# Two cross-attention layers: projections in halves, the context's transposes kept, bias rows moved to GpSimd

## The edit

K, V, Q and FC pieces are done in two steps in neighbouring units and PJ in three (`STEPS`; three short ones stay whole). The halves of K are those of its contraction, the others halves of the output. The unit tables and the units that have two chunks are new. The context is transposed raw, once per batch: block 2 transposes it for layer 0, stores the result in DRAM (`scr_ctxt`), and the later block that prepares layer 1 for the same batch reads it back instead of transposing. For layer 0 the mean is taken out of the weights (piece C, once), and GpSimd multiplies the transposed tiles with a row of reciprocal deviations, which is spread over the partitions through DRAM (`scr_rstd`). The first product of WO, a row of ones times the bias row, is gone: GpSimd adds the bias to `xin` and to the kept copy of `x1`. The norm of layer 1's queries is done one block earlier (`post == 0` in place of `prep == 1`). The transposes of maxima (MX) stand at the end of a unit, no longer between the two halves of scores.

```diff
+STEPS = {"K": 2, "V": 2, "Q": 2, "FC": 2, "PJ": 3}
+SHORT = (("K", 0, 3), ("K", 1, 3), ("V", 6))
...
+    2: {5: ("WO", 0), 7: ("WO", 1), 16: ("XT",), 19: ("Q",),
+        **tiles_at("T", 0, 1, 2, 3, 4, 6, 8), **k_at(11, 13, 15, 17, 21, 24, 27, 29),
+        **tiles_at("V", 31, 34, 37, 40, 43, 46, 47)},
+    3: {4: ("XT",), 5: ("WO", 0), 6: ("WO", 1), 10: ("HT",), 15: ("Q",), **k_at(1, 3, 8, 13, 17, 21, 28, 29),
+        **tiles_at("FC", 12, 19, 26, 33), **tiles_at("V", 24, 31, 37, 39, 47, 50, 34), **tiles_at("PJ", 42, 45)},
...
+            def store_turned(blk, k):
+                js, cs = turned_part(k)
+                hold(sp, misc_saved, blk.misc(("T", NT // 2)) + 1)
+                sp.dma_start(scr_ctxt[blk.prep_b][:, js, :, cs], ctxt[:, js, :, cs]).then_inc(turned_out, 16)
...
+            def spread_rstd(b, pj_done):
+                hold(sp, ctx_rstd, b + 1)
...
+                hold(sp, rstd_out, 32 * b)
+                hold(sp, misc_ready, pj_done)
...
+                sp.dma_start(rstd_bc, scr_rstd.unsqueeze(0).broadcast_to([P, S])).then_inc(rstd_in, 16)
...
+                        if blk.n0 == 2 and u == TURNED_LOAD_AT + CTX_STEP * k:
+                            hold(sp, scores_ready, 104 * n + 2 * u)
+                            load_turned(blk, blk.prep_b - 1, k)
...
+                    if loads_ctx(blk) and u == UNITS - 2:
+                        spread_rstd(next_prep_b(blk), blk.pieces_through(u))
...
+            def scale_turned(blk, k):
+                if k == 0:
+                    pool.wait_ge(rstd_in, 16 * blk.prep_b)
+                pool.wait_ge(misc_saved, blk.misc(("T", k)) + 1)
...
+                pool.tensor_tensor(ctxs[:, js, :, 0:w], ctxt[:, js, :, 0:w],
+                                   rstd_bc[:, P * js.start:P * js.start + w * nj].rearrange(
+                                       "p (j s) -> p j s", j=nj).unsqueeze(2).broadcast_to([P, nj, CH, w]),
+                                   ALU.mult).then_inc(ctx_scaled, 1)
...
-                    for c in range(CH):
-                        rhs = ctxt[:, 4 * ck:4 * ck + 4, c, :] if ck < 3 else ctxt[:, NT - 1, c, 0:LAST]
+                    for c in halves:
+                        rhs = src[:, 4 * ck:4 * ck + 4, c, :] if ck < 3 else src[:, NT - 1, c, 0:LAST]
...
-                    mm4(res[:, 0:D], ones_row[0:1, :], bias_row[0:1, blk.post, :], start=True, stop=False)
                     for k in range(NG // 2):
                         ins = mm4(res[:, 0:D], o_t[:, k, P * t:P * t + P], wo[blk.post][:, 2 * k, :],
-                                  start=False, stop=(k == NG // 2 - 1))
+                                  start=(k == 0), stop=(k == NG // 2 - 1))
...
-                        if piece and piece[0] == "MX":
-                            do_piece(blk, piece)
                         if cs:
                             chunk(blk, *cs[0])
                         scores(blk, u, 1)
                         if len(cs) > 1:
                             chunk(blk, *cs[1])
-                        if piece and piece[0] != "MX":
-                            do_piece(blk, piece)
+                        if u in blk.steps:
+                            do_piece(blk, *blk.steps[u])
```

More of the change, by code:

```diff
@@ L109, in __init__ @@
         self.attends = 0 <= n0 < 16
-        at = {}
+        at = dict(enumerate(FIRST)) if n0 < 0 else dict(AT.get(n0, {}))
         if self.attends:
+            assert not set(at) & set(MAXIMA_AT)
             at.update({u: m for u, m in MAXIMA_AT.items() if n0 < 15 or m[1] < NG})
[L113 to L120, removed]
         self.pieces = [at[u] for u in sorted(at)]
         self.at = {u: at[u] for u in sorted(at)}
+        self.steps = {}
+        for u, p in self.at.items():
+            n = STEPS.get(p[0], 1) if self.attends and p not in SHORT else 1
+            for k in range(n):
+                assert u - n + 1 + k not in self.steps
+                self.steps[u - n + 1 + k] = (p, k, n)
+        assert [p for _, (p, k, n) in sorted(self.steps.items()) if k == n - 1] == list(self.at.values())
         self.misc0 = 0
@@ L134, in outstanding @@
             return 0
-        saver = [{"K": 0, "Q": 0, "WO": 0, "PJ": 0, "MX": 0, "XT": 1, "HT": 1, "S": 0}.get(p[0], 2) for p in self.pieces]
+        saver = [{"K": 0, "Q": 0, "WO": 0, "PJ": 0, "MX": 0, "XT": 1, "HT": 1}.get(p[0], 2) for p in self.pieces]
         at = n = self.pieces.index(piece)
@@ L139, in outstanding, with pieces_through, turned_loads @@
         return min(at - n, 2)
+    def pieces_through(self, u):
+        return self.misc0 + sum(v <= u for v in self.at)
+    def turned_loads(self):
+        return 7 if self.n0 == 14 else self.i + 1
     def group(self, g):
@@ L364, in build @@
         ctx_normed = sem("ctx_normed")
+        ctx_scaled = sem("ctx_scaled")
+        rstd_out = sem("rstd_out")
+        rstd_in = sem("rstd_in")
+        turned_out = sem("turned_out")
+        turned_in = sem("turned_in")
         ln_stats = [sem(f"ln_stats{k}") for k in range(2)]
@@ L411, in next_ctx, with ctx_loads, loads_ctx, outputs_before @@
         def next_ctx(blk):
[L413 to L416, removed]
+            return {-1: 1, 0: 0, 1: 2, 3: blk.i + 3}[blk.n0]
+        def ctx_loads(blk):
+            return {-1: 1, 0: 2, 1: 4, 3: blk.i + 5}[blk.n0]
+        def loads_ctx(blk):
+            return blk.n0 == 1 or blk.n0 == 3 and blk.i < LOOPS - 1
         def next_prep_b(blk):
             return blk.i + (2 if blk.n0 == 1 else 3)
+        def outputs_before(blk):
+            return max(blk.n - 2, 0) // 2
+        def ctx_of(blk):
+            return ctxs if blk.prep == 0 and blk.attends else ctxt
         def ctx_load(sp, blk_b, k):
@@ L441, in fetch_queries, with turned_part @@
                              ).then_inc(first_q_in if blk.n0 < 0 and k == 0 else q_in[k], 16)
+        def turned_part(k):
+            if k == CTX_PARTS:
+                return slice(NT - 1, NT), slice(0, LAST)
+            w = (NT - 1) // CTX_PARTS
+            return slice(w * k, w * k + w), slice(0, P)
         @block.sync
@@ L552, in maxima_move, with load_turned @@
                              scr_max[slot].rearrange("(k a) t -> k (a t)", k=3)).then_inc(max_in, 16)
+            def store_turned(blk, k):
+                js, cs = turned_part(k)
+                hold(sp, misc_saved, blk.misc(("T", NT // 2)) + 1)
+                sp.dma_start(scr_ctxt[blk.prep_b][:, js, :, cs], ctxt[:, js, :, cs]).then_inc(turned_out, 16)
+            def load_turned(blk, blk_b, k):
+                js, cs = turned_part(k)
+                if k == 0 and blk.n0 == 2:
+                    hold(sp, turned_out, 16 * (CTX_PARTS + 1) * blk.prep_b)
+                    hold(sp, ctx_scaled, 7 * blk.prep_b)
+                if k == 0 and blk.n0 == 14:
+                    hold(sp, misc_ready, blk.misc0)
+                sp.dma_start(ctxt[:, js, :, cs], scr_ctxt[blk_b][:, js, :, cs]).then_inc(turned_in, 16)
+            def spread_rstd(b, pj_done):
+                hold(sp, ctx_rstd, b + 1)
+                with nc.allow_non_contiguous_dma(reason="a vector from columns"):
+                    sp.dma_start(scr_rstd[0:FULL].rearrange("(j p) -> p j", p=P), rstd[:, 0:NT - 1]
+                                 ).then_inc(rstd_out, 16)
+                    sp.dma_start(scr_rstd[FULL:S].unsqueeze(1), rstd[0:LAST, NT - 1:NT]).then_inc(rstd_out, 16)
+                hold(sp, rstd_out, 32 * b)
+                hold(sp, misc_ready, pj_done)
+                if b > 1:
+                    hold(sp, ctx_scaled, 7 * (b - 1))
+                sp.dma_start(rstd_bc, scr_rstd.unsqueeze(0).broadcast_to([P, S])).then_inc(rstd_in, 16)
             def visit(blk):
                 n = blk.n
+                if blk.n0 == 1:
+                    sp.wait_ge(misc_ready, blk.misc0)
+                    for k in range(CTX_PARTS + 1):
+                        ctx_load(sp, 0, k)
+                if blk.n0 == 14:
+                    for k in range(CTX_PARTS + 1):
+                        load_turned(blk, blk.prep_b, k)
                 if 0 <= blk.n0 < 16:
@@ L566, in visit @@
                     kind = piece[0] if piece else None
+                    if kind == "MX":
+                        maxima_move(blk, piece[1])
                     if kind in ("K", "Q"):
                         split_out(blk, piece)
+                    if blk.n0 in (0, 2) and piece == ("T", NT // 2):
+                        for k in range(CTX_PARTS + 1):
+                            store_turned(blk, k)
                     if piece == ("WO", 1) and blk.post == 0 and blk.prep == 0:
@@ L572, in visit @@
                                      ).then_inc(x_in, 16)
[L573 to L577, removed]
+                    if kind == "MX" and blk.n0 < 0:
+                        for k in range(CTX_PARTS + 1):
+                            ctx_load(sp, 1, k)
                     for k in range(CTX_PARTS + 1):
```

(96 more changed lines are left out.)

100 lines of the change are left out of this document (57 added, 43 removed), and 9 rows, old and new, of tables (PREP0_AT, PREP0_FIRST_AT, PREP1_AT).

## The program it belongs to

```python
# layer 0: the context is normed, the queries are not
a = layer_norm(ctx, gamma, beta)
Q, K, V = x @ Wq.T, a @ Wk.T, a @ Wv.T
x = x + tanh(gate) * (softmax(Q K^T * scale, mask) V) @ Wo.T

# layer 1: the queries are normed, the context is not
q = layer_norm(x, ln1_w, ln1_b) @ q_w + q_b
k, v = ctx @ k_w + k_b, ctx @ v_w + v_b
hidden = (softmax(q k^T * scale, mask) v) @ cproj_w + cproj_b + x
y = gelu(layer_norm(hidden, ln2_w, ln2_b) @ fc_w + fc_b)      # 256 -> 1024
return hidden + y @ proj_w + proj_b
```

## The kernel as it stood

| what | value |
|---|---|
| median of 3 runs | 1911.11 us (1907.91 to 1917.55) |
| the profiled execution | 1905.82 us |
| its span | 1904.0 us, granted TensorE clock 0.980 |
| VectorE, ScalarE, GpSimd busy | 69%, 66%, 24% |
| chain that ended last | PE 74%, DVE 12%, ACT 4%, DMA 3% |
| DMA | 179.10 MB, mean 94 GB/s |

### Profiler output for the unedited kernel

How to read it: one execution, slowest core, us unless ns; L and a number is a source line. 1 busy time by engine, 2 the same in 40 slices (tenths; PEclk the granted TensorE clock), 3 DMA queues, 4 the chain that set the end, 5 groups by cost and what they waited for, 6 DMA issues and landing times.

```text
span 1904.0 us, 82610 instructions
## 1 busy us (share of the span) xinstructions
PE 1791.4 (94%) x37060; PEld 1159.8 (61%) x37060; DVE 1321.4 (69%) x2293; ACT 1247.9 (66%) x2271; POOL 466.3 (24%) x505
## 2 busy tenths in 40 slices
PE   6789999999999999999899998999999999999996
PEld 5346656665766657666576665766566655766653
DVE  4677777767677776777667677676767767677752
ACT  3157767676577765777667676677666766576783
POOL 3041014104241043311432024310334104211030
PEclk8699999999999999999999999999999999999998
DMA  7615353353314343253432534235242353314200
GB/s 192 152 42 129 89 140 73 84 138 96 101 50 110 102 118 79 65 127 86 114 97 63 128 91 115 67 84 138 73 119 51 87 128 97 100 42 115 65 3 12
DMA packets 149814, 179.10 MB, mean 94 GB/s; under 512 B 35924, under 2 KB 113789, under 8 KB 149461
## 3 DMA queue, kind: packets, MB, share of 16 engines
q1 hardware_dynamic: 147125, 170.73, 34.4%
q10 hardware_dynamic: 2144, 2.90, 0.6%
q0 software_dynamic: 192, 0.20, 0.1%
HBM read 125.33 MB, written 48.16 MB: 91 GB/s over the span
## 4 chain that ended last, share of the span: by engine, by line
PE 74%; DVE 12%; ACT 4%; DMA 3%; POOL 2%; issue 2%; SPq 2%; ACTq 0%; POOLq 0%
PE p_misc L1209 24%; PE p_mx L1209 15%; PE p_sc L1209 15%; PE p_acc L1262 15%; DVE maxes L939 6%; PE p_misc L1283 3%; DVE rest L1027 2%; ACT parts L781 2%; DMA scr_max<-max_rows 2%; DVE parts L1038 1%; ACT z L814 1%; DMA scr_k<-parts 1%; POOL ctxn L637 1%; DVE st L981 1%; PE p_mx L1199 1%
## 5 line engine op out<-in xcount | busy, mean ns | idle before, releaser
L939 DVE TENSOR_REDUCE maxes<-p_mx 128x1 f32<-128x802 f32 x1024 | 983.3, 984 | 276.0 <-PE p_mx L1209 272.3
L836 ACT ACTIVATE prob<-p_sc 128x512 f32<-128x512 f32 (+1 forms) x1664 | 961.1, 598 | 236.7 <-PE p_sc L1209 214.8
L1209 PE MATMUL p_sc<-qst,kst 100*32 100x256 bf16 x13056 | 710.4, 274 | 11.0 <-DMA qst<-scr_max 7.0
L1209 PE MATMUL p_mx<-kst,qst 97*32 97x401 bf16 x8192 | 582.0, 341 | 26.6 <-DVE maxes L939 25.2
L1209 PEld LDWEIGHTS p_sc<-qst,kst 100*32 100x32 bf16 x13056 | 404.7, 97 | 274.6 <-ACT prob L836 70.1
L1262 PE MATMUL p_acc<-prob,vals 128*17 128x256 f32 x6656 | 544.0, 382 | 0.3 <-ACT prob L836 0.3
L1209 PEld LDWEIGHTS p_mx<-kst,qst 97*32 97x32 bf16 x8192 | 241.1, 96 | 63.2 <-DVE maxes L939 54.1
L670 POOL TENSOR_TENSOR parts<-rest,parts 128x512 bf16<-128x512 f32 (+1 forms) x141 | 137.6, 976 | 550.6 <-DVE parts L1038 550.6
L1262 PEld LDWEIGHTS p_acc<-prob,vals 128*17 128x17 f32 x6656 | 197.3, 97 | 107.0 <-issue 65.0
L1209 PE MATMUL p_misc<-ctxt,wk 128*32 128x512 f32 (+1 forms) x1952 | 190.9, 502 | 8.4 <-ACT z L814 7.3
L1209 PE MATMUL p_misc<-wv,ctxt 128*32 128x256 f32 (+1 forms) x3060 | 192.3, 379 | 0.0
(11 more groups left out here) (161 smaller groups left out, 1099.9 us busy)
## 6 DMA issues: line engine op xcount, KB each, us to landing
kst<-scr_k SPq DMA_DIRECT2D x384, 200.1 KB
scr_k<-parts SPq DMA_DIRECT2D x95, 384.0 KB, 3.2
ctxn<-in_ctx_dram SPq DMA_DIRECT2D x64, 384.0 KB
qst<-scr_q SPq DMA_DIRECT2D x378, 32.0 KB, 2.9
scr_q<-parts SPq DMA_DIRECT2D x15, 384.0 KB, 2.9
xin<-in_x_dram SPq DMA_DIRECT2D x8, 256.0 KB, 2.8
out_dram<-y SPq DMA_DIRECT2D x8, 256.0 KB, 2.0
scr_k<-parts SPq DMA_DIRECT2D x31, 48.8 KB, 2.5
```

Source lines behind the costliest of these rows:

```text
L836: act.activation(prob[0:rows, u % 2, 2 * half:2 * half + 2, :].rearrange("p h t -> p (h t)"), p_sc[0:rows, half, :], ACT.Exp).then_inc(exp ...
L939: dve.tensor_reduce(maxes[:, c:c + 1], p_mx[:, c % 2, :, 0:CW], AX.XY, ALU.max).then_inc(chunk_done, 1)
L1209: ins = mm(into[r0:r1, :], weights[:, r0:r1], moving, start=start, stop=stop)
```

## Timing with the edit

The kernel now needs 3.2% more time.

The kernel became slower: 1970.86 us (1966.49 to 1977.32, 4 runs) against 1909.51 us before (4 runs), a ratio of 1.0317 with an interval of 1.0271 to 1.0363. 1851 us was forecast.

What follows compares the result with a forecast made beforehand. TensorE, busy for 1791.4 of 1904.0 us, was taken to bound the kernel; 36 us of its work and 24 us of its waits made 60 us, 1911 - 60 = 1851 us, range 1818 to 1884 us.

Steps and rivals of the forecast that it cites:

- halves that were to give 24 us: Projections done in halves: exponentials and maxima come at a steadier pace, saving 24 of TensorE's 60 us of mid-kernel waits.
- the 36 us for work taken from TensorE: Layer 1 transposing in seven blocks (29 us) and WO's bias products (19.7 us) leave TensorE; 36 us of that saved.
- The discount of a quarter for groups that overlap: TensorE's groups overlap, so perhaps three quarters of the 48 us of removed group time are its own, 36 us.
- The stored data ride on queues with room to spare: Stored transposes go over DMA queues moving 94 GB/s on average; no cost was put in the sum for them.
- GpSimd's wait for the row: At block starts GpSimd awaits the deviations, delaying sums' division, maxima, chunks: 5 us in 14 blocks, 70 us; slower, chance 0.08.

## Afterwards

### Why the prediction was wrong

**The main cause.** The kernel took 1971 us in place of 1910 mainly because seven stores to DRAM put a row of 1601 reciprocal deviations there in pieces of 4 bytes. Some 4.5 to 6.6 us behind each of them ScalarE stood still for 2.9 to 4.3 us, because the semaphore counts by which TensorE reports finished work came late (up to 5.0 us for scores, at most 0.44 before the change). TensorE stood still for 1.3 to 3.0 us, at five of the seven stores in the middle of a group of matmuls, ahead of one that waits for no semaphore, and its granted clock was at the lower level for 3.4 us or more afterwards. With the same numbers stored as 128 rows of 52 bytes, and nothing else changed but the order in which they are read, the kernel took 1917.6 us, 1.0013 of before. With the 4-byte store alone added to the kernel before, and nothing reading it, that kernel took 1963.5 us, 1.0255 of before (1.0222 to 1.0289). Done alone this one transfer costs 47 us, and undoing it gives 53 (60 if each kernel is set against the kernel before run beside it); the whole loss was 61.

**The miss, added up.** From 1851 to 1971 us are 120. The stores made 53 of them; halves that were to give 24 us cost 19, which makes 43; transposes of maxima at a unit's end, in no term of the sum, cost 11; and of the 36 us for work taken from TensorE 24 came, 12 less; that is 119. The stores made the kernel slower, but without them it would still have been no faster than before: the forecast of a gain failed by the halves as well.

That each piece is a packet of its own shows on the pages. The page of the kernel as changed:

```profile
DMA packets 169666, 196.45 MB, mean 100 GB/s; under 512 B 51626, under 2 KB 129163, under 8 KB 169315
```

and of the kernel with rows of 52 bytes:

```profile
DMA packets 159264, 196.68 MB, mean 103 GB/s; under 512 B 41224, under 2 KB 118761, under 8 KB 158913
```

The bytes are nearly the same; 10,402 packets under 512 bytes are gone, and seven stores of 1601 pieces less seven of 128 rows are 10,311. The Trainium skill says in DMA: Bandwidth & Descriptors, Rules for kernel authors, that a strided last dimension becomes one descriptor for each element; the count agrees. The same page of the Trainium skill, Anatomy of one DMA, puts most of a DMA's fixed time into the confirmation of the write, for DMAs that GpSimd issues, and says that with DRAM as the target it can be surprisingly long. These stores are issued by SyncE, and a late confirmation shows there too: the records of the small packets end 2.9 us after the first of the two stores of block 4 is issued, their recorded completion counts come, but for one at 1.3 us, 6.7 to 9.6 us after it (1.3 to 3.2 with rows of 52 bytes), and the load that waits for both is issued at 9.6 us. Why TensorE's counts, which have no part in this transfer, come late at the same time, no run shows.

**Point by point.**

- *TensorE bounds the kernel, and 36 us of its own work go.* Right as to the work. With the rows of 52 bytes, every projection whole and the transposes of maxima back between the halves of scores TensorE is busy for 1752.5 us against 1791.4, 39 us less, and the six blocks that no longer transpose were 5.7 us shorter each already in the kernel as changed. The discount of a quarter for groups that overlap was sound. As time, 24 us of it were saved.
- *The stored data ride on queues with room to spare, so they cost nothing.* This is the step that failed first. It priced the new transfers by bytes (94 GB/s on average) and not by pieces: the row is 6 KB, and its seven stores cost 47 to 53 us. The stored transposes, 1.6 MB a batch, did no visible harm, though no run took them out.
- *GpSimd's wait for the row was named as the way to a slower kernel, by the division of sums.* The right transfer, and the mechanism was there but small. VectorE waited 16.0 us for GpSimd's division of sums (0.5 before, 1.9 with rows of 52 bytes), and in block 0 TensorE waited 9.3 us for the scaled tiles (2.0 with rows of 52 bytes). Most of the loss doesn't come that way: the store alone, with no reader and no GpSimd behind it, cost 47 us, and ScalarE's long holes ended with late counts from TensorE and not with GpSimd.
- *Halves smooth the units, 24 us.* The second step that failed, wrong in sign. With each projection whole again the kernel took 1898.3 us against 1917.6 with halves: the halves cost 19 us. One PSUM bank serves all pieces, and a piece that starts a unit earlier can meet a bank that hasn't been saved: TensorE's wait for VectorE's `rest` (what VectorE takes from the bank when K and Q are split) was 36.6 us with halves and 3.7 us with whole pieces. Nor do halves shorten the work: by the starts of TensorE's scores in the even blocks, two units with a half of V each take 2.08 us apiece where no second chunk falls on them, and before the change a unit with a whole V takes 2.95 and a unit without one 1.22, the same sum.
- *The moved transposes of maxima* stood in no term of the sum. Put back between the two halves of scores they gave 11 us (1906.8 against 1917.6 us). At the unit's end other pieces waited 9.8 us for VectorE's copy of them, and that wait is gone with them put back.

With all three undone, the change that is left takes 1889.8 us against 1913.4, 24 us less. The 39 us that TensorE no longer works didn't all become time, since its idle time rose from 113 to 138 us in the profiled executions, whose span fell by 14 us (1904.0 to 1890.3): the wait of the products for VectorE's maxima is 35.3 us (25.2 before), and 15.0 us for exponentials (2.0) and 19.2 us for VectorE's rest ahead of the transposes of maxima (0.5) are nearly new.

What stays open: why TensorE's counts come late and TensorE stops behind such a store, and whether the number of pieces or their size does it. The instructions themselves come by DMA, 288 packets of 16 KB in the kernel as changed. The Trainium skill describes in Runtime: NRT & Kernel Launch, Instruction fetch mechanics, that each sequencer fetches its next page over a DMA queue of its own. A late fetch isn't what kept ScalarE, as it starts 0.02 us after its count, nor what made TensorE's first count in block 4 late, as TensorE went on to start matmuls for 1.4 us after the scores were done; whether one made TensorE stop afterwards was not tried. Block 0 is still 9 us and block 14 still 5.5 us longer than before with all three undone; they have tables of their own, and no run took them apart.

### What to carry to other kernels

Price a new transfer by its pieces, not by its bytes alone: keep a vector that lies across partitions in one row for each partition (52 bytes here), and let the reader take it in steps. Where one engine is busy for 94% of the span, splitting its work more finely has little to smooth, and each split needs a free buffer a step earlier. When a view names no releaser for a wait, look up when the count was recorded that it waits for: here the work had been done 3.5 us before.

### What the runs showed of the hardware that was not expected

- Behind a store of 1601 pieces of 4 bytes to DRAM the semaphore counts of matmuls that have nothing to do with it came late: 14 of TensorE's 1664 counts for scores by 1.2 to 5.0 us in the changed kernel, 12 by 2.3 to 7.2 us in the kernel before with the store added, and none by more than 0.44 us in the kernel before or in any with rows of 52 bytes. ScalarE, which waits for these counts, stood still for 2.9 to 4.3 us in the one and for up to 6.9 us in the other; TensorE stopped in the middle of groups of matmuls.
- The recorded completion counts of that store came, but for one at 1.3 us, 6.7 to 9.6 us after its issue in block 4, though its packets' records end after 2.9 us; with rows of 52 bytes they came after 1.3 to 3.2 us.
- TensorE's granted clock fell to 0.50 after idle stretches of 1.3 to 3 us behind these stores, and stayed there for at least 3.4 us, which at half speed is 1.7 us of work lost beside the hole itself.
